# Graph layer and transformer block on one core: the attention's last low part of a pair moves from GpSimd to VectorE, and VectorE's order around the turn with it

## The diff under test

Unit 24 of a pair's second head is lowered by VectorE and no longer by GpSimd. VectorE does it between the next pair's high Q (of its second head) and the other two splits, which change places: high K now comes before low Q. In the first head of a pair the first rough products and their maxima move a unit on (3, 5, 7, 9 become 4, 6, 8, 9.5), and the second copy of sums moves from unit 13 to unit 15. `wait_lo` counts the low parts by the new division.

```diff
--- before.py
+++ after.py
@@ -962,8 +962,8 @@
         PAIR = 2 * UNITS
 
 
-        ROUGH_AT = ((3, 5, 7, 9, 11, 13, 15, 17, 19, 21), (6, 8, 9.5, 11, 12.5, 14, 15.5, 17, 20, 21.5))
-        OUT_AT = ((9, 13, 19, 23), (8, 14, 19, 23))
+        ROUGH_AT = ((4, 6, 8, 9.5, 11, 13, 15, 17, 19, 21), (6, 8, 9.5, 11, 12.5, 14, 15.5, 17, 20, 21.5))
+        OUT_AT = ((9, 15, 19, 23), (8, 14, 19, 23))
         MAXIMA_AT = ((23,), (18.5, 23))
         TURNED_M = ((T,), (8, T))
         NUM_AT = ((8, 13, 18, 22), (9, 13, 18, 22))
@@ -977,16 +977,17 @@
             n = UNITS * e + j
             return n % 3, 2 if n < 2 else 3
 
-        def by_pool(j):
-
-            return j % 5 in (0, 2, 4)
+        def by_pool(e, j):
+
+            return j % 5 in (0, 2, 4) and (e, j) != (1, UNITS - 1)
 
         def wait_lo(eng, p, e, j):
 
             n = UNITS * e + j
-            pool = by_pool(j)
-            each = sum(by_pool(k) == pool for k in range(PAIR))
-            count = sum(by_pool(k) == pool for k in range(n + 1)) - sum(by_pool(k) == pool for k in range(n + 1, 0))
+            of = [by_pool(k // UNITS % 2, k % UNITS) for k in range(-LAG, PAIR)]
+            pool = of[n + LAG]
+            each = sum(o == pool for o in of[LAG:])
+            count = sum(o == pool for o in of[LAG:n + 1 + LAG]) - sum(o == pool for o in of[n + 1 + LAG:LAG])
             eng.wait_ge(sem("pr_lo_pool" if pool else "pr_lo"), each * p + (count + 3))
 
         def attention_pe(pe):
@@ -1336,12 +1337,14 @@
                 if isinstance(p, int) and p == H // 2 - 1 and g >= len(LAST_AT):
                     last.then_inc(sem("late_rows"), 1)
 
-            def head(p, e, other, steps, ending):
+            def head(p, e, other, steps, ending, ahead=None):
                 for j in range(UNITS):
                     for at in (j - 0.5, j):
                         if other is not None and at in ROUGH_AT[e]:
                             maximum(*other, ROUGH_AT[e].index(at))
-                    if not by_pool(j):
+                    if not by_pool(e, j):
+                        if j == UNITS - 1 and ahead:
+                            ahead()
                         lower_part(dve, p, e, j, "pr_lo")
                     if j in OUT_AT[e]:
                         ending(OUT_AT[e].index(j))
@@ -1361,8 +1364,8 @@
                 split(p + 1, 0, 0)
                 split(p + 1, 0, 2)
                 head(p, 1, (p + 1, 0), {SPLIT_AT: lambda: split(p + 1, 0, 1), SPLIT_AT + 1: lambda: split(p + 1, 0, 3)},
-                     lambda g: outputs(p, 1, g))
-                for step in (0, 2, 1):
+                     lambda g: outputs(p, 1, g), lambda: split(p + 1, 1, 0))
+                for step in (1, 2):
                     split(p + 1, 1, step)
                 outputs(p, 1, NG - 1)
 
@@ -1798,7 +1801,7 @@
 
             def head(p, e, steps):
                 for j in range(UNITS):
-                    if by_pool(j):
+                    if by_pool(e, j):
                         lower_part(pool, p, e, j, "pr_lo_pool")
                     if j in steps:
                         steps[j]()
```

## The program it belongs to

```python
h = x @ W; alpha = softmax over the edges of each node   # two graph layers first
x = x + gnn(layernorm(x))
# then the block on y = layernorm(x), N = 1250 tokens:
q, k, v = split(layernorm(y) @ Wqkv)                     # 12 heads of 64
attn = softmax(q @ k.T * 64 ** -0.5)                     # 1250 x 1250 per head
y = y + (attn @ v) @ Wproj
y = y + moe(layernorm(y))                                # 8 experts, top 2
```

## Where the time went without the edit

| what | value |
|---|---|
| time, three runs | 1449.79 us median (1443.35 to 1450.26) |
| span of the profiled execution | 1445.5 us |
| TensorE matmul busy | 1372.6 us (95%) |
| VectorE busy | 1131.8 us (78%) |
| ScalarE busy | 911.3 us (63%) |
| GpSimd busy | 433.8 us (30%) |
| low parts on GpSimd (L1260) | 180, 1436 ns each |
| low parts on VectorE (L1260) | 120, 836 ns each |
| period of one pair of heads | 94.45 us (773.73 to 868.18 us, the same wait in two turns) |
| mean granted TensorE clock | 0.991 |

### Profiler output for the unedited kernel

One profiled execution on the slowest core, in us unless ns is written; L12 is line 12 of the kernel. 1 busy time (PEld: TensorE's weight loads), 2 busy tenths in 40 slices (PEclk: granted clock), 3 DMA queues, 4 the chain that ended last, 5 costly groups with the idle time before them and its releaser, 6 DMA issues.

```text
span 1445.5 us, 25539 instructions
## 1 busy us (share of the span) xinstructions
PE 1372.6 (95%) x8947; PEld 1314.0 (91%) x8947; DVE 1131.8 (78%) x1553; ACT 911.3 (63%) x1607; POOL 433.8 (30%) x336
## 2 busy tenths in 40 slices
PE   4998999999999998899999999999998999899997
PEld 3897889899999998899999999999998997799996
DVE  6999999657997624768868778689687888888885
ACT  7887776333674321757668487584787311799995
POOL 1000000000000100636446356363576300455453
PEclk9999999999999999999999999999999999999999
DMA  7001001321445500000000000000011596467651
GB/s 215 11 17 47 22 22 33 99 86 41 160 139 172 170 0 23 1 1 23 1 0 22 0 22 0 0 22 0 3 42 55 144 310 153 132 154 183 154 102 19
DMA packets 49988, 101.20 MB, mean 70 GB/s; under 512 B 8180, under 2 KB 24018, under 8 KB 49902
## 3 DMA queue, kind: packets, MB, share of 16 engines
q1 hardware_dynamic: 41641, 76.05, 17.1%
q0 software_dynamic: 7488, 22.26, 7.7%
q10 hardware_dynamic: 773, 1.79, 0.5%
HBM read 69.23 MB, written 33.71 MB: 71 GB/s over the span
## 4 chain that ended last, share of the span: by engine, by line
PE 70%; DVE 5%; issue 3%; ACT 1%; POOL 1%; DMA 1%; POOLq 0%; ACTq 0%; DVEq 0%
PE ps L457 14%; PE ps L458 14%; PE ps L459 14%; PE ps L1028 5%; PE ps L1073 4%; PE ps L1075 4%; PE ps L1052 4%; PE ps L1074 4%; PE ps L1054 4%; PE ps L1497 1%; POOL prlo L1260 1%; DVE mcol L1297 1%; PE ps L813 1%; DVE prlo L1260 1%; PE ps L1515 1%
## 5 line engine op out<-in xcount | busy, mean ns | idle before, releaser
L1260 POOL TENSOR_TENSOR prlo<-prob,prhi 125x500 fp32r<-125x500 f32 x180 | 257.2, 1436 | 250.2 <-ACT prob L1198 249.3
L1297 DVE TENSOR_REDUCE mcol<-ps 125x1 f32<-125x1250 f32 x120 | 175.0, 1458 | 77.0 <-PE ps L1028 75.6
L1196 ACT ACTIVATE prhi<-ps 125x500 fp32r<-125x500 f32 x300 | 177.2, 591 | 70.6 <-PE ps L1054 63.7
L1073 PE MATMUL ps<-prhi,vhi 125*128 125x250 f32 x600 | 171.8, 286 | 12.8 <-POOL prlo L1260 8.4
L1198 ACT ACTIVATE prob<-ps 125x500 f32<-125x500 f32 x300 | 176.7, 589 | 1.7 <-DVE prlo L1260 1.7
L1075 PE MATMUL ps<-prlo,vhi 125*128 125x250 f32 x600 | 168.3, 281 | 0.0
L1074 PE MATMUL ps<-prhi,vlo 125*64 125x250 f32 x600 | 167.4, 279 | 0.0
L1052 PE MATMUL ps<-qst,kst 128*125 128x250 f32 x600 | 155.9, 283 | 3.1 <-issue 1.3
L1054 PE MATMUL ps<-q,k 128*125 128x250 f32 x600 | 153.6, 280 | 0.0
L457 PE MATMUL ps<-hhi,pthl 125*125 125x384 f32 x400 | 153.5, 384 | 0.0
L1808 POOL MEMSET q<- 128x2500 f32 x1 | 2.2, 2187 | 467.9 <-PE ps L459 467.9
(11 more groups left out here) (365 smaller groups left out, 3854.9 us busy)
## 6 DMA issues: line engine op xcount, KB each, us to landing
w1all<-in_L_ffn_W_dram SPq DMA_DIRECT2D x8, 1152.0 KB, 11.0
w2st<-in_L_ffn_W_dram SPq DMA_DIRECT2D x8, 1152.0 KB
wqst<-in_L_ffn_Wqkv_dram SPq DMA_DIRECT2D x12, 384.0 KB, 4.1
out_dram<-accr POOLq DMA_DIRECT2D x10, 375.0 KB, 8.1
hid_d<-tin SPq DMA_DIRECT2D x10, 336.0 KB
hin<-hid_d SPq DMA_DIRECT2D x10, 336.0 KB
xres<-in_x_dram SPq DMA_DIRECT2D x10, 336.0 KB
out_dram<-xres SPq DMA_DIRECT2D x10, 336.0 KB
```

The costliest lines, as they stand in the source:

```text
L1073: pe.matmul(ps[:, b:b + GQ], vhi[:, e, kt, :], hi, start=kt == 0, stop=False)
L1196: act.activation(prhi[:, n % RING, :], bank(3 + n % 3, P, 2 * GQ), ACT.Exp, scale=float(HD) ** -0.5)
L1260: eng.tensor_tensor(prlo[:, n % RING, :], prob[:, n % 3, :], prhi[:, n % RING, :].bitcast(f32), ALU.subtract)\
L1297: dve.tensor_reduce(mcol[:, e, t:t + 1], ps[0:P, 0:N], AX.X, ALU.max, negate=True).then_inc(sem("max"), 1)
```

## A guess before measuring

The prediction took TensorE to bound the attention stage. From 1449.8 us it took about 3.5 us, with 1.5 to 4 us gained at five turns and perhaps 1 us lost to the moved copy: 1446.3 us, range 1440 to 1452.

## Measured

The kernel now needs 1.1% more time.

The changed kernel takes 1462.57 us (median of 5, 1460.35 to 1463.09) against 1446.17 us before (median of 5, 1443.35 to 1450.26): ratio 1.0108, 95% interval 1.0095 to 1.0121. It is slower by 16.4 us.

A forecast was written before the change was run, and what follows sets the result against it.

The forecast's parts named there:

- TensorE sets the time in the attention: Attention stage: TensorE hardly stops; any gain lies in its listed waits, 6.6, 4.2 and 2.6 us over 550 us.
- The turn loses 1.1 us to GpSimd's two low parts in a row: Turn between pairs: 0.3 to 0.8 us of about 1.1 us lost is gained, 1.5 to 4 us for five turns.
- VectorE's own low part of unit 1: At the turn: TensorE asks for it near 773.8, it is ready at 774 to 775, so only part is gained.
- The split of q that was to shrink from 2.41 us: VectorE's split at the turn: should take less than 2.41 us if VectorE's splits and GpSimd disturb each other less.
- The moved copy: Mid head: copy of sums takes 0.42 us from ahead of the maximum; at most 0.4 us per first head, perhaps 1 in all.
- The rough products a unit on: At the turn: the rough product before unit 1 comes a unit later, so TensorE asks near 773.8; no term of its own.
- The other side: VectorE waited for at unit 1 and packed maxima (9.5, 11, 13): 1 to 2 us in each of six first heads, 1458 us.
- The chance of 0.08: Whole kernel: the predicted chance that the change makes it slower by over 0.5%.

## Looking back

### Why the prediction was wrong

The forecast was 1446.3 us, a gain of 3.5 us on the 1449.8 us that three runs of the kernel before had shown (five runs: 1446.17 us). The changed kernel took 1462.57 us, slower than the kernel before by 16.4 us or 1.1%. **The main cause is the order in which VectorE and GpSimd start two instructions in the middle of a pair's first head.** Both read two tensors from SBUF, and the one that starts later is held up until the other is nearly done. Before, VectorE's split of the projection weights started 0.04 us ahead of GpSimd's low part (its subtraction for unit 12) and took 0.95 us; with the rough products a unit on it starts 0.08 us behind and takes 2.03 us, and VectorE, late now, loses at the next meetings too. In the third pair this costs 2.70 of the 2.91 us that the pair grew by, and the same stretch in the five loop pairs makes 12.1 of the 15.5 us between the profiled spans. The Trainium skill, "SBUF — State Buffer", section "Who interferes with whom", has the rule: the one of the two that issues first holds a shared pair of ports for the whole instruction. The trace agrees, with 0.95 us for the split when it is first and 2.03 us when it is second. Three one-element memsets (0.27 us) ahead of that split in the unchanged kernel, which only turn the order, made it 1458.22 us; holding GpSimd back at that one place in the changed kernel brought it from 1462.57 to 1453.38 us.

Step by step:

- *TensorE sets the time in the attention, and what the change can give back lies in its waits.* Right for a gain: the waits for GpSimd's low parts fell from 6.6 to 2.2 us. It says nothing on what can be lost, and the range was drawn as if it did.
- *The turn loses 1.1 us to GpSimd's two low parts in a row, and 0.3 to 0.8 us of it comes back at each.* The direction was right, and as a gain of the whole the size was too large. With the low part and the order of the splits changed alone, the turn of the third pair became 0.4 us shorter, within that range, but the end of the pair 0.2 us longer. The loop's pairs became 0.1 to 0.35 us shorter (the first 1.5 us, at a higher granted clock, 1.00 for 0.92), the last pair 1.3 us longer, and the kernel took 1446.94 us: no difference. There the rough product waits 0.25 us for the low Q instead; in the whole change it is VectorE's own low part of unit 1 that is waited for, 0.74 us, as the prediction feared. The split of q that was to shrink from 2.41 us did not: it took 2.42 us and 2.41 us.
- *The moved copy takes 0.42 us from ahead of the maximum, perhaps 1 us in all.* Not seen: with the copy put back in the changed kernel its pairs took 97.25 to 97.43 us against 97.37 to 97.62, and the kernel 1465.56 us, at a lower granted clock in its last pair and behind it.
- *The rough products a unit on, which the prediction took for a matter of the turn.* This is the step that failed. The prediction gave the new table no term in its sum. Alone in the unchanged kernel it makes 1458.95 us, 12.8 of the 16.4 us. With products at 8, 9.5 and 11, VectorE's chain of low part, copy and maximum behind the maximum of 8 (0.67 + 0.42 + 1.46 = 2.55 us) is longer than the 2.45 us in which TensorE comes from 9.5 to 11 where it need not wait. So the product at 11 waits, and a product that waited takes 0.84 us where one without a stop takes 0.74: VectorE's maximum and its split come 0.1 us later behind it (2.84 for 2.74 us), GpSimd's low part does not (2.76 for 2.78 us), and a lead of 0.04 us becomes a lag of 0.08. The 9.5 alone, with the one before left at 7, does not do it: 1447.44 us.
- *The other side: VectorE is the one waited for where the maxima are packed closer, 1 to 2 us in each first head, 1458 us.* This is where it happened, and 2.7 us in a pair was its size. The reason given was VectorE's load, which is not what decides: nearly the same work takes 15.4 us with the split 0.04 us ahead, and 18.0 us with it 0.28 us behind. The chance of 0.08 was far too low. The trace of the kernel before had the warning: the split of q in 2.41 us at the turns where the others take 1.45 us, and two weight splits of one shape in 0.95 and 1.57 us. The prediction read the first as a disturbance that would shrink, not as a choice that a tenth of a microsecond can turn, and did not use the second.

Between the new table of rough products alone (1458.95 us) and the whole change lie 3.6 us, and 4.4 us between the two profiled spans. 2.9 us of these are in the first pair (99.58 against 96.70 us), nearly all ahead of the product at 11, at a granted clock of 0.84 against 1.00. 1.1 us are in the last (82.48 against 81.41 us, to the start of the output projection), where VectorE's low part of unit 1 is waited for 2.25 us, and with the table alone GpSimd's low part of unit 0 for 0.66 and VectorE's of unit 1 for 0.34 us. Why the clock was lower in the one profiled run than in the other stays open, and so does whether it was in the other runs.

### What to carry to other kernels

When instructions of one engine and one shape have two durations in a trace, look at what the neighbour engine started just before them, and how close the starts are: a start that is won by 0.04 us is a term of the sum with a sign of its own, and any shift upstream can turn it. On such a pair of engines, let the one with slack go second on purpose, with a wait that orders the two; here that wait, on the engine that could afford it, was worth 9 us. Before moving one item of a tuned order, add up the partner engine's chain between the two points that bind it, and treat a sum that comes within 0.1 us of the other engine's time as a collision: in this kernel a wait of under 0.1 us was enough to make the product behind it 0.1 us longer.

### What the runs showed of the hardware that was not expected

- A VectorE subtraction of two SBUF tensors (128 x 768) takes 0.95 us when it starts 0.02 to 0.34 us ahead of GpSimd's subtraction (125 x 500), and 2.02 to 2.03 us when it starts 0.07 to 0.15 us behind it, over the first weight splits of all loop pairs of the eight kernels. Further behind, by 0.18 to 0.31 us, it takes 1.77 to 1.90 us. GpSimd's takes 1.27 to 1.36 us when it is 0.07 to 0.15 us ahead, and 2.04 us when it is 0.04 us behind. The loser ends 0.1 us or so sooner than its full duration behind the winner's end would give: 789.13 + 2.04 = 791.17 against 790.04 + 1.27 = 791.31.
- The loss isn't paid once. The first 1.08 us made VectorE come behind GpSimd's start at three more low parts, and meet GpSimd at the second split with 1.2 us of its instruction still to run in place of 0.8 us: 2.27 us more in the pair that was read. Both weight splits take 2.02 to 2.03 us in all five pairs.
- A rough product (three matmuls) that had to wait takes 0.82 to 0.87 us, and most of those that follow a matmul without a stop 0.73 to 0.75 us, in all eight kernels (600 to 1050 us). A wait too short to be listed still moves what hangs on the product.
- VectorE's mean low part rose from 836 to 894 ns and GpSimd's fell from 1436 to 1390 ns, though work was taken off GpSimd: three of VectorE's in the pair that was read found GpSimd ahead of them (0.95, 1.26 and 1.63 us in place of 0.67 or 0.68 us).
